# A four-layer graph network: one-hots compared step by step with a scalar operand, and the last layer's messages moved to ScalarE

### What does this kernel compute?

```python
# GAT:     out = segment_sum(h[src] * alpha, dst)        # alpha: softmax over the edges of a node
# SchNet:  w = ssp(ssp(edge_feats @ We1.T + be1) @ We2.T + be2);  agg = segment_sum(h[src] * w, dst)
# last:    h_low  = relu(segment_sum(w_low[:, None]  * (x @ W_low)[src],  dst))
#          h_high = relu(segment_sum(w_high[:, None] * (x @ W_high)[src], dst))
x = _layernorm(x + _L0_gnn_ref(...)); x = _layernorm(x + _L1_gnn_ref(...))
x = _layernorm(x + _L2_gnn_ref(...)); x = _layernorm(x + _L3_gnn_ref(...))
```

### What does the change do?

- A new `compare_steps` makes the eight one-hots of a group with eight `tensor_scalar` instructions, with the step's column of `dsel` as a scalar operand. It stands in for the one `tensor_tensor` over 128x1024 in GAT2, SchNet and the last layer.
- In the last layer ScalarE makes the messages, 16 copies with a scale per group, where VectorE had one `tensor_tensor` over 128x1024.
- In GAT2 the messages of a group are eight `tensor_scalar` where there was one `tensor_tensor` over 128x512.
- In SchNet the sum `u1`, the sum `m2` and the product into `xa` are four pieces of 128 columns each.

```diff
+        def compare_steps(onehots_of, n0, weight=None):
+            for j in range(G):
+                if weight is None:
+                    last = V.tensor_scalar(onehots_of[:, j, :], lane[:, :], dsel[:, n0 + j:n0 + j + 1], None, ALU.is_equal)
...
 # aggregate (last layer)
+                @block.scalar
+                def _(act):
+                    for g in range(REAL):
+                        if g >= 2:
+                            act.wait_ge(done, g - 1)
+                        act.wait_ge(gathered[g % RING], 16 * G * (g // RING + 1))
+                        for j in range(G):
+                            for h in range(2):
+                                last = nc.scalar.activation(messages[:, g % 2 * G + j, h * D:(h + 1) * D], xa[:, g * G + j, 0:D], ACT.Copy,
+                                                            scale=weight[:, g * G + j, h:h + 1])
+                        last.then_inc(ready, 1)
...
-                        V.tensor_tensor(oh[:, half, :], lane[:, :].unsqueeze(1).to_broadcast([P, G, P]),
-                                        dsel[:, g * G:(g + 1) * G].unsqueeze(2).to_broadcast([P, G, P]),
-                                        ALU.is_equal).then_inc(onehot_ready, 1)
-
-                        dve.wait_ge(gathered[g % RING], 16 * G * (g // RING + 1))
-                        V.tensor_tensor(messages[:, half, :].rearrange("p b (h x) -> p b h x", h=2),
-                                        xa[:, g * G:(g + 1) * G, 0:D].unsqueeze(2).to_broadcast([P, G, 2, D]),
-                                        weight[:, g * G:(g + 1) * G, :].unsqueeze(3).to_broadcast([P, G, 2, D]),
-                                        ALU.mult).then_inc(ready, 1)
+                        compare_steps(oh[:, half, :], g * G).then_inc(onehot_ready, 1)
...
 # GAT2 (attend)
+                        compare_steps(oh[:, s % 2, :].rearrange("p (j e) -> p j e", j=G), s * G).then_inc(oh_made, 1)
...
-                            at = here(s)[:, :, 0:F]
-                            V.tensor_tensor(at, at, here(s)[:, :, F:F + 1].to_broadcast([P, G, F]), ALU.mult).then_inc(messages_ready, 1)
+                            for j in range(G):
+                                at = here(s)[:, j, 0:F]
+                                last = V.tensor_scalar(at, at, here(s)[:, j, F:F + 1], None, ALU.mult)
+                            last.then_inc(messages_ready, 1)
...
 # SchNet
-                    V.tensor_tensor(u1, m1, e1, ALU.add).then_inc(u_ready, 1)
+                    for k in range(4):
+                        at = slice(k * P, (k + 1) * P)
+                        last = V.tensor_tensor(u1[:, at], m1[:, at], e1[:, at], ALU.add)
+                    last.then_inc(u_ready, 1)
...
+                        for k in range(4):
+                            at = slice(k * P, (k + 1) * P)
+                            last = V.scalar_tensor_tensor(out=m2[:, at], in0=z2[:, at], scalar=0.0, in1=e2[:, at], op0=ALU.max, op1=ALU.add)
+                        last.then_inc(f_sum, 1)
...
+                        for j in range(0, G, 2):
+                            rows_of_pair = xa[:, (g - 1) * G + j:(g - 1) * G + j + 2, 0:D]
+                            last = V.tensor_tensor(rows_of_pair, rows_of_pair, m2[:, j * D:(j + 2) * D].rearrange("p (g d) -> p g d", g=2), ALU.mult)
+                        last.then_inc(f_sum, 1)
...
+                        compare_steps(onehots[:, (slot % 2) * G:(slot % 2 + 1) * G, :], g * G).then_inc(onehot_ready, 1)
```

More of the change, by code:

```diff
@@ L332, in load_steps @@
                 skip_runtime_bounds_check_because="the staircase clamps it to the last block")[1]
+        def compare_steps(onehots_of, n0, weight=None):
+            for j in range(G):
+                if weight is None:
+                    last = V.tensor_scalar(onehots_of[:, j, :], lane[:, :], dsel[:, n0 + j:n0 + j + 1], None, ALU.is_equal)
+                else:
+                    last = V.tensor_scalar(onehots_of[:, j, :], lane[:, :], dsel[:, n0 + j:n0 + j + 1], weight[:, n0 + j:n0 + j + 1],
+                                           ALU.is_equal, ALU.mult)
+            return last
         def frame_sums(start, narrow=False):
@@ L916, in onehots @@
                                 dve.wait_ge(oh_kept[s % 2], 16 * (s // 2))
-                        V.tensor_tensor(oh[:, s % 2, :].rearrange("p (j e) -> p j e", j=G), lane[:, :].unsqueeze(1).to_broadcast([P, G, P]),
-                                        dsel[:, s * G:(s + 1) * G].unsqueeze(2).to_broadcast([P, G, P]),
-                                        ALU.is_equal).then_inc(oh_made, 1)
+                        compare_steps(oh[:, s % 2, :].rearrange("p (j e) -> p j e", j=G), s * G).then_inc(oh_made, 1)
                     def messages_of(s):
@@ L1759, in body @@
                         dve.wait_ge(exp2, (g - 1) * 3 + 3)
-                        V.scalar_tensor_tensor(out=m2, in0=z2, scalar=0.0, in1=e2, op0=ALU.max, op1=ALU.add).then_inc(f_sum, 1)
+                        for k in range(4):
+                            at = slice(k * P, (k + 1) * P)
+                            last = V.scalar_tensor_tensor(out=m2[:, at], in0=z2[:, at], scalar=0.0, in1=e2[:, at], op0=ALU.max, op1=ALU.add)
+                        last.then_inc(f_sum, 1)
                         dve.wait_ge(f_sum, (g - 1) * 2 + 1)
                         dve.wait_ge(gathered[(slot - 1) % RING], (r + 1 if slot else r) * (16 * G))
-                        V.tensor_tensor(xa[:, (g - 1) * G:g * G, 0:D], xa[:, (g - 1) * G:g * G, 0:D],
-                                        m2.rearrange("p (g d) -> p g d", g=G), ALU.mult).then_inc(f_sum, 1)
+                        for j in range(0, G, 2):
+                            rows_of_pair = xa[:, (g - 1) * G + j:(g - 1) * G + j + 2, 0:D]
+                            last = V.tensor_tensor(rows_of_pair, rows_of_pair, m2[:, j * D:(j + 2) * D].rearrange("p (g d) -> p g d", g=2), ALU.mult)
+                        last.then_inc(f_sum, 1)
                     if inside(g):
@@ L1776, in body @@
                             dve.wait_ge(done, g - 1)
-                        V.tensor_tensor(onehots[:, (slot % 2) * G:(slot % 2 + 1) * G, :], lane[:, :].unsqueeze(1).to_broadcast([P, G, P]),
-                                        some(dsel, g * G, G).unsqueeze(2).to_broadcast([P, G, P]),
-                                        ALU.is_equal).then_inc(onehot_ready, 1)
+                        compare_steps(onehots[:, (slot % 2) * G:(slot % 2 + 1) * G, :], g * G).then_inc(onehot_ready, 1)
                 Vector(dve)[V.memset(xa[:, :, D:X1], 1.0)]
```

### Where does the old version spend its time?

How to read it: one execution, slowest core, us unless ns; L and a number is a source line. 1 busy time by engine, 2 the same in 40 slices (tenths; PEclk the granted TensorE clock), 3 DMA queues, 4 the chain that set the end, 5 groups by cost and what they waited for, 6 DMA issues and landing times. The chain is left out here.

```text
span 4236.7 us, 47100 instructions
## 1 busy us (share of the span) xinstructions
PE 2386.5 (56%) x11570; PEld 1858.2 (44%) x11570; DVE 1954.5 (46%) x4539; ACT 1470.5 (35%) x3277; POOL 2642.6 (62%) x2653
## 2 busy tenths in 40 slices
PE   4377776213466468777653567764467763333334
PEld 2244443102455456566542455553355662233232
DVE  3488887402345634444324455644355652222214
ACT  1355553221122059888720334540235640000001
POOL 1777771177777147777717777707777716777770
PEclk8677777555555555555555578975568875555556
DMA  2455552133344212111112233412233411111110
GB/s 82 136 143 141 139 144 65 40 81 103 119 141 150 80 48 53 49 49 48 38 25 65 83 105 119 137 59 62 73 102 125 135 53 32 24 24 24 24 22 8
DMA packets 251066, 334.35 MB, mean 79 GB/s; under 512 B 89777, under 2 KB 144821, under 8 KB 250820
## 3 DMA queue, kind: packets, MB, share of 16 engines
q1 hardware_dynamic: 159300, 199.44, 14.5%
q0 software_dynamic: 91520, 131.96, 13.2%
HBM read 278.08 MB, written 53.08 MB: 78 GB/s over the span
## 5 line engine op out<-in xcount | busy, mean ns | idle before, releaser
L545 POOL DMA_INDIRECT x_all<-table,src_i x1760 | 1712.0, 973 | 965.0 <-issue 530.1
L303 POOL DMA_INDIRECT x_all<-table,src_i x880 | 925.6, 1052 | 495.6 <-issue 267.6
L700 PE MATMUL ps<-x_all,arena 128*128 128x272 f32 (+1 forms) x1760 | 566.9, 484 | 207.1 <-DVE arena L967 112.2
L700 PEld LDWEIGHTS ps<-x_all,arena 128*128 128x128 f32 x1760 | 403.5, 291 | 343.1 <-DVE x_all L931 162.2
L753 ACT ACTIVATE work<-x_all,score 128x65 f32<-128x65 f32 x1760 | 430.0, 335 | 237.4 <-PE ps L700 193.7
L629 PE MATMUL ps<-arena 128*128 x2640 | 366.1, 265 | 188.2 <-DVE x_all L808 134.4
L700 PE MATMUL ps<-work,arena 128*128 128x130 f32 x1760 | 345.9, 350 | 210.6 <-DVE x_all L967 178.9
L355 PE MATMUL ps<-arena 128*128 128x128 f32 x880 | 205.3, 427 | 393.4 <-DVE arena L395 393.4
L700 PEld LDWEIGHTS ps<-work,arena 128*128 128x128 f32 x1760 | 291.2, 239 | 249.1 <-DVE x_all L967 211.3
L629 PEld LDWEIGHTS ps<-arena 128*128 128x128 bf16 x2640 | 267.8, 102 | 292.9 <-issue 214.3
L355 PEld LDWEIGHTS ps<-arena 128*128 128x128 f32 x880 | 190.5, 329 | 409.5 <-issue 409.5
(11 more groups left out here) (282 smaller groups left out, 3385.7 us busy)
## 6 DMA issues: line engine op xcount, KB each, us to landing
arena<-onehots SPq DMA_DIRECT2D x110, 512.0 KB
x_all<-table,src_i POOLq DMA_INDIRECT x2640
arena<-dst_in_block SPq DMA_DIRECT2D x110, 256.0 KB, 3.7
onehots<-arena SPq DMA_DIRECT2D x55, 512.0 KB, 2.7
arena<-onehots_turned SPq DMA_DIRECT2D x110, 256.0 KB
onehots_turned<-arena SPq DMA_DIRECT2D x55, 256.0 KB, 3.5
arena<-ea_in SPq DMA_DIRECT2D x440, 32.0 KB
score<-flags SPq DMA_DIRECT2D x104, 32.0 KB
```

Of the source, the lines that this page charges most:

```text
L303: pool.indirect_dma_start(out=xa[:, n, 0:D], out_offset=None, in_=table, in_offset=bass.IndirectOffsetOnAxis(ap=src_i[:, n:n + 1], axis=0) ...
L545: pool.indirect_dma_start(out=xr[:, n % (held * G), 0:width], out_offset=None, in_=table, in_offset=bass.IndirectOffsetOnAxis(ap=src_i[:, ...
L700: nc.tensor.matmul(ps[:, STEP_BANK + n % BANKS, 0:W], oh[:, s % 2, j * P:(j + 1) * P], row, start=True, stop=True).then_inc(done, 1)
```

### How long did it take before?

| what | us |
|---|---|
| median of three runs | 4231.49 |
| profiled execution: its own time, and its span | 4238.61, 4236.7 |
| busy: PE, DVE, ACT, POOL | 2386.5, 1954.5, 1470.5, 2642.6 |
| gathers of GAT2: first start to last end | 830.29 to 1402.71 |
| gathers of SchNet: first start to last end | 1520.73 to 2111.30 |
| gathers of the last layer: first start to last end | 3517.92 to 4120.54 |

### What happened to the run time?

Faster: a run takes 1.5% less time than it did.

The kernel after takes 4167.68 us in the median (4165.98 to 4170.22, four runs) against 4233.51 us in the same comparison (4229.32 to 4236.11): a ratio of 0.9846, 95% interval 0.9829 to 0.9863, so 66 us less. The profiled spans are 4236.7 and 4164.7 us, 72.0 us apart.

What follows compares the result with a forecast made beforehand. The prediction took GpSimd's gathers as the bound where the change acts: 92 us less waiting, minus about 4 (last layer), 6 (GAT2) and 1 us (SchNet), net 81 us, gives 4150 us, 8 times in 10 between 4126 and 4186.

Steps and rivals of the forecast that it cites:

- The main cause: GpSimd's gathers wait for the end of one two-SBUF-input VectorE instruction; shorter instructions were to remove 92 us of waiting.
- The last layer's term: Last layer: each group's messages hit a gather for about 1.0 us, 55 us in all; 5 us stay.
- The 4 us that were to be given back at the end: End of the last layer: 16 ScalarE copies follow the last landing in place of 1.23 us, about 4 us lost.
- SchNet's term: SchNet: 40 us of gather waiting fall to 15 us, with 1 us given back; 24 us net.
- GAT2's term: GAT2: 23 us of gather waiting fall to 6 us, with about 6 us given back; a gain of 11 us.
- the last groups: GAT2 after its gathers end, where VectorE sets the pace: eight small instructions outlast one, about 6 us lost.
- The prediction's rival: Eight comparisons hold a gather like one instruction and SchNet's longer VectorE work outgrows the gathers: about 4290 us; slower 0.05.

### Why the forecast of about 81 us held in direction and nearly in size, and which steps missed

**The main cause stands.** The kernel got faster because GpSimd's gathers wait less for VectorE's instructions. The prediction said that a gather which starts while VectorE is inside an instruction with two SBUF inputs waits until that instruction ends, so that short instructions make short waits. They did: "waiting", what the gathers took above the 0.944 us of a free one, shrank in all three changed layers. In the last layer 54.0 us of it became 2.3 and the gathers' span went from 602.6 to 551.0 us; with that layer alone changed the kernel took 4170.72 us against 4224.01, 53 us less and most of the whole gain of 66 us (4233.51 to 4167.68, timed apart). That it is the length of one instruction, not the engine or the amount of work, was shown with the messages back on VectorE: in one instruction the gathers waited 31.5 us, in eight pieces 7.5 us, and the kernel took 4191.98 us beside 4221.53 for the kernel before on the same chip, and 4168.08 us beside 4224.01; the intervals of the two ratios lie apart, 0.9906 to 0.9947 and 0.9852 to 0.9894.

The Trainium skill's page "SBUF — State Buffer", section "SBUF: two separate sides", says that VectorE and GpSimd share a pair of ports as an exclusive lock: whichever starts first has it for the whole instruction, and a VectorE instruction with two SBUF inputs takes part in this against a GpSimd operation that reads SBUF. On the gather's side the trace agrees: a gather of 0.94 us became 1.99 us and was let go at the end of a 1.22 us instruction. On VectorE's side it shows less: an instruction that began 0.04 us ahead of a gather and did not hold it took 1.30 us, not the gather's 0.94 us more.

In sum the gathers of the three layers got 105.7 us shorter where 92 were forecast, and in the pair of traces 29.6 us came back in GAT2 and 4.9 in the last layer where 11 in all were forecast. The total came nearer than its parts, and that is luck: in these traces the last layer gave 46.8 us where 46 were forecast and SchNet 32.4 where 24 were, which covered part of GAT2's loss of 8.4 where a gain of 11 was forecast.

**The last layer's term was right in size, its reason incomplete.** The prediction said that the messages of each group hit a gather. They do so only when they start at least some 0.05 us ahead of it; otherwise the comparison behind them caught the next gather, 0.94 and then 1.96 us in one group of the trace. Messages held 47 gathers and comparisons 7 in that trace, but 24 and 29 in another of the same kernel, with nearly the same waiting, 54.0 and 54.7 us. With short comparisons and one long message instruction 27 gathers were held for about 1 us each, so both instructions mattered. The 4 us that were to be given back at the end are not shown: from the last gather's end to the end of the kernel it went from 116.2 to 121.1 us in the first pair of traces, but it took 115.7 to 125.9 us in the four traces that share the changed last layer, and 118.3 in the second trace of the kernel before.

**SchNet's term is uncertain, which the prediction did not see, and by the timed runs it was too large.** It took the 40 us of waiting in one trace as the layer's price and forecast 24 us net. The pair of traces gives 32, but another trace of the unchanged kernel showed only 20.6 us of waiting there, and the gain against that one is 11 us. In time, with GAT2 as before and the last layer changed, the kernel took 4170.72 us with SchNet as before and 4156.18 us with SchNet changed: 14.5 us. The product of weights and gathered rows starts when a group lands, within hundredths of a us of a gather; a start 0.06 us ahead cost 0.51 us, a start 0.02 us ahead next to nothing. After the change the waiting was 6 to 9 us in every trace with SchNet changed. What shifts the landings from one run to the other stays open.

**GAT2's term failed.** The prediction gave GAT2, GAT's second convolution, 17 us of gathers less 6 us for the last groups, a gain. The gathers did get shorter by 21.2 us, but from the last gather to SchNet's first it took 147.7 us where it had taken 118.0, so 29.6 us came back, and the stretch from GAT2's first gather to SchNet's first grew from 690.4 to 698.9 us. Two things were missed. The price: eight comparisons and eight messages lengthened VectorE's run by 1.24 us in a round; a 128x128 comparison with the scalar read from `dsel` took 301 ns, not the 240 ns that the trace of the kernel before had for a comparison with a constant, and a message of 64 columns still 274. And the place: TensorE waits for that run in every round of sums, not in the last groups alone, 2.27 us instead of 1.03 in one of them, and two rounds that did not wait for gathers came 8.22 us apart instead of 6.93. The sums fell behind: after the last gather had ended the comparisons of 10 groups were still to come, where it had been 8, and VectorE's waiting for gathers in GAT2 shrank from 252.7 to 187.7 us without the layer ending sooner. With GAT2 alone put back as it was, its stretch took 692.1 us and the kernel 4156.18 us; with only its messages put back, the stretch took 688.4 us and the kernel 4161.21 us, against 4224.01 for the kernel before. So the loss goes with VectorE's longer run in GAT2, and by that one trace with the eight small messages above all.

The Trainium skill's page "VectorE: DVE Perf Modes", section "The TRN2 errata — SBUF-src ops pay a fixed extra latency per instruction", says that a VectorE instruction on SBUF runs over its specified time by a fixed cost and not by a factor. The trace agrees that a large part is fixed: a message of 64 columns took 274 ns where a comparison of 128 took 301, though the two are different operations.

### What carries over to other kernels?

Where GpSimd's gathers set the pace, look for gathers that are longer than their neighbours, and cut the VectorE instructions with two SBUF inputs that they meet; the wait ends with one instruction, so pieces are enough and another engine isn't needed. Cut only where VectorE's run is not what TensorE waits for: each piece costs its fixed part again, and in GAT2's chain of sums that came to more than the gathers gave. Whether an instruction that starts at a landing holds a gather was decided here by some hundredths of a us in its start, so one trace of such waits is not a price.

### What did the runs show of the hardware that was not expected?

A 128x1024 instruction with two SBUF inputs that starts 0.05 us ahead of a gather costs it 1.05 us, and one that starts 0.04 us ahead costs it nothing. The same unchanged code of SchNet waited 41.8 us in one trace and 20.6 us in another. In the last layer after the change the longest gather took 1.06 us, 0.12 us more than a free one, beside runs of eight comparisons that took 1.66 us, about 0.3 us for a single one. The prediction's rival, that eight in a row hold a gather like one instruction, did not come.
